# Rounding scale of h from its largest value, output scales by pairs, 1024-wide Silu and product, second half one tile sooner: a one-core attention and feed-forward kernel on Trainium2

## The chip, the core and the metric

The kernel runs on one core of one Trainium2 chip. Its five engines run side by side, each in its own program order, and meet only at semaphores: TensorE (PE: matmuls and transposes into PSUM), VectorE (DVE), ScalarE (ACT), GpSimd (POOL; it can't read PSUM) and SyncE (SP, which issues DMAs here). The metric is the device time of one execution in microseconds; less is better.

## The reference

A batch of 16 sequences of 64 tokens with 256 features goes through an attention-like layer with exponential gates (16 heads), a residual sum, and a feed-forward layer whose weights are rounded to -1, 0, 1 and whose activations are rounded to eight bits per token. The change touches the feed-forward layer and what stands just ahead of it:

```python
def rmsnorm(x):
    return x * jax.lax.rsqrt(jnp.mean(x * x, axis=-1, keepdims=True) + 1e-06)
def activation_quant(x):
    scale = 127.0 / jnp.clip(jnp.max(jnp.abs(x), axis=-1, keepdims=True), EPS, None)
    return jnp.clip(jnp.round(x * scale), -128, 127) / scale
def bitlinear(x, w):
    xn = rmsnorm(x)
    xq = activation_quant(xn)
    return jnp.einsum('bsi,oi->bso', xq, weight_quant(w))
h = jax.nn.silu(bitlinear(x, w1)) * bitlinear(x, w2)      # 1024 features
return bitlinear(h, w3)                                   # back to 256
```

So each token of h needs its largest absolute value (for the rounding), and its sum of squares (for the root mean square). The rounded integers themselves depend on the largest value alone as long as the clip of EPS isn't reached.

## The kernel before, in words

The 1024 tokens are eight tiles of 128 (TILES = 8, HALF = 4). The attention layer works in two halves of four tiles; its last chunks of scores run to about 50 us. Then the feed-forward layer goes tile by tile, i = 0 to 7, and the order on every engine is the order of the code. For the input x of that layer three groups are prepared: tiles 0 and 1, tiles 2 and 3, and tiles 4 to 7 (the second half). A group passes `statistics` (DVE: mean and variance of x1, L870 to L876), `centre_x` (ACT, L588), `largest_x` and `factors_x` (DVE, L885 to L899), `quantise_x` (DVE, ACT or POOL: x times its scale plus a constant that makes the fp16 format round to integers), `transpose_x` on PE, and an evacuation into xqT. POOL adds `inverse_root` and `scales_of_x`.

One tile i of the layer, before:

- PE: for f = 0, 1 the gates (w1q) and ups (w2q) of 512 features each, in banks 2f and 2f+1 (L1279); then `transpose_h(i - 3)` (TLAG = 3, L1251) and `down(i - 4)` (LAG = 4, L1264). In the first three tiles `keep_warm` runs matmuls on zeros (L1052), 14, 8 and 10 of them, and 2 near the end.
- ACT: a Silu for each 512 (L686), the square of h with its sum (L704), the evacuation of an even hT (L694), and the scaling of the output `otmp` (L723). In tile 7 it also rounds h of tile 6 (L715).
- DVE: the product of 512 ups with the Silu (L1009, twice), the largest value of h (L1021), the odd hT (L1000), and, from POOL's result, `clip_maximum` (L979) and `scales` (L984, L985).
- POOL: `inverse_rms` (L435, L437, L438: sum of squares to inverse root mean square, a power), `quantise_h` of the tile before (L445), `scale_out` (L452) and `add_residual(i - 4)` (L459). SP then stores the tile.

The rounding scale of h thus goes ACT square, POOL inverse root, DVE clip and reciprocal, POOL rounding. `link` marks an instruction whose result the next one of the same engine needs: the engine waits for its own semaphore. In the names of the trace D and kbd are buffers that hold the Silu and h in this part, C holds the outputs, fs and ts are small tables of one value per token and tile.

Of the kernel before, what the change touches and what calls it, by code (L numbers as in the profile page):

```python
# [24 lines left out]
F32 = mybir.dt.float32  # L25
# [3 lines left out]
X = mybir.AxisListType.X  # L29
# [32 lines left out]
LAG = 4  # L62
Y_BANK = (7, 5)
TLAG = 3
# [27 lines left out]
def build(nc, x, ctxT, vpair, wgate, bgate, lnw, w1T, w2T, w3T, cf, cb, ch, cd, out):  # L92
# [3 lines left out]
    with ctx:  # L96
# [71 lines left out]
        ts = sb("ts", [P, 13, TILES])  # L168
# [13 lines left out]
        sil = D  # L182
# [16 lines left out]
            up_done sil_ready h_ready am_ready ss_ready rn_ready qs_ready hq_ready hT_ready  # L199
            hqT_even hqT_odd down_done clip_ready os_ready o_scaled out_ready act_hq_ready last_hq_ready last_ready""".split()  # L200
# [80 lines left out]
        def _(pool):  # L281
# [149 lines left out]
            def inverse_rms(t):  # L431

                pool.wait_ge(s["ss_ready"], t + 1)
                pool.wait_ge(s["c_ready"], group_of(t) + 1)
                link(g.tensor_scalar(fs[:, 1, t:t + 1], fs[:, 0, t:t + 1], ts[:, 9, t:t + 1], RMS_EPS,  # L435
                                     ALU.mult, ALU.add))
                link(g.tensor_tensor(fs[:, 2, t:t + 1], fs[:, 1, t:t + 1], nhalf[:, 0:1], ALU.pow))  # L437
                g.tensor_tensor(fs[:, 3, t:t + 1], fs[:, 2, t:t + 1], ts[:, 8, t:t + 1], ALU.mult  # L438
                                ).then_inc(s["rn_ready"], 1)
# [8 lines left out]
            def scale_out(t):  # L448

                pool.wait_ge(s["clip_ready"], t + 1)  # L450
                pool.wait_ge(s["wmean_ready"], 3)
                g.tensor_scalar(ts[:, 10, t:t + 1], fs[:, 5, t:t + 1], wmean[:, 2:3], 1.0 / QMAX, ALU.mult, ALU.mult  # L452
                                ).then_inc(s["os_ready"], 1)

# [5 lines left out]

            for i in range(TILES + LAG):
                if i < TILES:
                    inverse_rms(i)
                if 1 <= i < TILES - 1:
                    quantise_h(i - 1)
                    scale_out(i - 1)
                if i == TILES - 1:
                    scale_out(i - 1)
                if i == TILES:
                    scale_out(i - 1)  # L470
                if i == 0:
                    scales_of_x(1)
                if i == 1:
                    inverse_root(2)
                if i == 2:
                    quantise_x(range(HALF + 2, TILES))
                    scales_of_x(2)
                if LAG <= i < TILES + LAG - 2:
                    add_residual(i - LAG)

        @block.scalar
        def _(act):
# [197 lines left out]

            for i in range(TILES + LAG):
                if i < TILES:
                    act.wait_ge(s["sx_ready"], group_of(i) + 1)
                    for f in range(2):
                        act.wait_ge(s["up_done"], 2 * i + f + 1)
                        a.activation(sil[:, f, :], bank[2 * f][:, :], ACT.Silu, scale=ts[:, 7, i:i + 1]  # L686
                                     ).then_inc(s["sil_ready"], 1)
                t = i - TLAG
                if 0 <= t < TILES and t % 2 == 0:

                    act.wait_ge(s["hT_ready"], t + 1)
                    if t >= 2:
                        act.wait_ge(s["down_done"], t - 1)
                    a.activation(hqT[:, t % 2, :], bank16[(4, 6)[t % 2]], ACT.Copy, bias=-ROUND16  # L694
                                 ).then_inc(s["hqT_even"], 1)
# [639 lines left out]
```

## Time and profile before

| | before |
|---|---|
| time, median of 3 runs | 104.71 us (103.81 to 105.97) |
| the profiled execution | 104.14 us, its span 102.4 us |
| PE busy | 85.7 us (84%) |
| DVE busy | 76.8 us (75%) |
| ACT busy | 71.1 us (69%) |
| POOL busy | 71.9 us (70%) |
| granted TensorE clock, mean | 0.95 |

The span runs from the first to the last instruction; the times are those of the profiled execution. Busy shares are means over the whole kernel. A row of a time line gives the start, the duration, and in brackets the idle time before it and what ended that. The granted clock is a share of full speed: 1.00 is 2.4 GHz, 0.50 is 1.2 GHz.

### The profile page before, as it was taken

The numbers are of one execution on the slowest core, as the hardware profiler recorded it, in microseconds if no ns is written. First come the engines' busy times: TensorE is split into PE (matmuls) and PEld (weight loads), VectorE is DVE, ScalarE is ACT, GpSimd is POOL, SyncE is SP. The second block draws the span as 40 slices with busy tenths as digits, with TensorE's granted clock in tenths as the row PEclk, the third lists the DMA queues.
The fourth block names the chain that finished last, engine by engine and source line by source line (L and its number), as shares of the span: only waits on it lengthen the run. The fifth ranks groups of instructions, "written<-read, shape, count | busy, mean of one in ns | idle before, by whom it ended". The sixth has DMA issues, their size and how long they took to land.

```text
span 102.4 us, 3227 instructions
## 1 busy us (share of the span) xinstructions
PE 85.7 (84%) x1263; PEld 51.2 (50%) x1263; DVE 76.8 (75%) x200; ACT 71.1 (69%) x136; POOL 71.9 (70%) x131
## 2 busy tenths in 40 slices
PE   5995997999999999998379999797069989969920
PEld 2333964635696687667333344342043766547610
DVE  1067799898588766796899998999395797999620
ACT  0403696996969888985878696695656699699400
POOL 7920018989999899969989974087844478988710
PEclk9999999999999999999965599999985999999999
DMA  4899992179710000000000000000000001011250
GB/s 26 288 363 356 399 403 78 24 250 367 253 19 6 3 6 3 6 6 6 0 0 0 0 0 0 0 0 0 3 6 0 0 0 51 0 51 51 68 185 12
DMA packets 6643, 8.43 MB, mean 82 GB/s; under 512 B 1484, under 2 KB 5324, under 8 KB 6628
## 3 DMA queue, kind: packets, MB, share of 16 engines
q1 hardware_dynamic: 6016, 7.80, 21.9%
q10 hardware_dynamic: 612, 0.42, 2.3%
q8 instruction: 10, 0.16, 0.7%
q14 instruction: 5, 0.04, 0.1%
HBM read 6.97 MB, written 1.25 MB: 80 GB/s over the span
## 4 chain that ended last, share of the span: by engine, by line
POOL 33%; DVE 30%; PE 17%; issue 7%; DMA 5%; ACT 4%; POOLq 0%; DVEq 0%; ACTq 0%
PE bank L1279 9%; POOL vbd L315 6%; DMA xs<-x 5%; PE bank L1052 4%; POOL hq L445 3%; DVE kbd L1009 3%; DVE st L744 3%; PE bank L1264 3%; POOL w1f L355 3%; POOL w2f L355 3%; POOL hw L376 2%; DVE q L755 2%; POOL w1f L364 2%; POOL w2f L364 2%; DVE fs L1021 2%
## 5 line engine op out<-in xcount | busy, mean ns | idle before, releaser
L1052 PE MATMUL bank<-warm 128*128 128x512 bf16 x79 | 21.0, 415 | 1.2 <-DVE warm L738 1.2
L1052 PEld LDWEIGHTS bank<-warm 128*128 128x128 bf16 x79 | 8.1, 106 | 11.7 <-issue 4.1
L1009 DVE TENSOR_TENSOR kbd<-bank,D 128x512 f32<-128x512 f32 x16 | 10.5, 686 | 4.4 <-ACT D L686 4.3
L939 DVE TENSOR_TENSOR C<-bank,D 128x512 f32<-128x512 f32 x16 | 10.3, 684 | 3.4 <-PE bank L1108 3.1
L1279 PE MATMUL bank<-w1q,xqT 128*128 128x512 bf16 x32 | 11.4, 442 | 1.8 <-ACT xqT L607 0.7
L686 ACT ACTIVATE D<-bank,ts 128x512 f32<-128x512 f32 x16 | 10.4, 680 | 1.5 <-PE bank L1279 1.2
L1279 PE MATMUL bank<-w2q,xqT 128*128 128x512 bf16 x32 | 11.2, 437 | 0.0
L1171 PE MATMUL bank<-vbd,C 128*64 128x34 f32 x256 | 9.2, 226 | 1.9 <-DVE C L939 1.9
L620 ACT ACTIVATE D<-bank 128x512 f32<-128x512 f32 x16 | 9.3, 592 | 2.1 <-PE bank L1129 1.8
L704 ACT ACTIVATE sq<-kbd 128x1024 f32<-128x1024 f32 x8 | 8.4, 1053 | 2.4 <-DVE kbd L1009 2.4
L1171 PEld LDWEIGHTS bank<-vbd,C 128*64 128x64 f32 x256 | 8.2, 137 | 3.3 <-DVE C L939 2.7
L1021 DVE TENSOR_REDUCE fs<-kbd 128x1 f32<-128x1024 f32 x8 | 9.7, 1215 | 0.0
L1108 PE MATMUL bank<-qT,kbd 32*64 32x64 f32 x512 | 9.3, 220 | 0.0
L1264 PE MATMUL bank<-w3q,hqT 128*128 128x256 bf16 x64 | 8.2, 273 | 0.9 <-DVE hqT L1000 0.9
L1108 PEld LDWEIGHTS bank<-qT,kbd 32*64 32x64 f32 x512 | 8.2, 133 | 0.5 <-issue 0.2
L435 POOL TENSOR_SCALAR fs<-fs,ts 128x1 f32<-128x1 f32 x8 | 2.1, 264 | 8.5 <-issue 5.9
L445 POOL TENSOR_SCALAR hq<-kbd,fs 128x1024 f16<-128x1024 f32 x6 | 6.7, 1119 | 0.6
L334 POOL TENSOR_SCALAR gparts<-gm 128x128 bf16<-128x128 f32 x2 | 0.6, 310 | 9.1 <-DVE gm L790 9.0
L1264 PEld LDWEIGHTS bank<-w3q,hqT 128*128 128x128 bf16 x64 | 5.8, 98 | 1.9 <-DVE hqT L1000 1.4
L744 DVE BATCH_NORM_STATS2 st<-xs 128x6 f32<-128x256 f32 x8 | 2.8, 414 | 4.7 <-DMA xs<-x 4.7
L386 POOL TENSOR_TENSOR x<-hn,xs 128x256 f32<-128x256 f32 x8 | 5.6, 721 | 1.0 <-DVE hn L861 1.0
L1279 PEld LDWEIGHTS bank<-w2q,xqT 128*128 128x128 bf16 x32 | 3.6, 111 | 5.0 <-issue 2.2
(134 smaller groups left out, 200.3 us busy)
## 6 DMA issues: line engine op xcount, KB each, us to landing
xs<-x SPq DMA_DIRECT2D x2, 512.0 KB, 6.4
kT<-ctxT SPq DMA_DIRECT2D x2, 512.0 KB, 7.5
vs<-vpair SPq DMA_DIRECT2D x2, 512.0 KB, 8.9
w1f<-w1T SPq DMA_DIRECT2D x1, 1024.0 KB, 12.2
w2f<-w2T SPq DMA_DIRECT2D x1, 1024.0 KB, 5.0
w3f<-w3T SPq DMA_DIRECT2D x1, 1024.0 KB, 8.0
out<-C SPq DMA_DIRECT2D x8, 128.0 KB, 1.7
gd<-gparts SPq DMA_DIRECT2D x2, 96.0 KB, 3.2
```

The costliest lines, as they stand in the source:

```text
L445: g.tensor_scalar(hq[:, t % 2, :], hb[:, t % 4, :], fs[:, 6, t:t + 1], ROUND16, ALU.mult, ALU.add).then_inc(s["hq_ready"], 1)
L620: a.activation(D[:, c % 3, :], bank[c % 2][:, :], ACT.Exp).then_inc(s["D_ready"], 1)
L686: a.activation(sil[:, f, :], bank[2 * f][:, :], ACT.Silu, scale=ts[:, 7, i:i + 1]).then_inc(s["sil_ready"], 1)
L704: a.activation(hsq, hb[:, i % 4, :], ACT.Square, accum_out=fs[:, 0, i:i + 1]).then_inc(s["ss_ready"], 1)
L939: v.tensor_tensor(C[:, c % 2, :], bank[2 + c % 2][:, :], D[:, c % 3, :], ALU.mult).then_inc(s["C_ready"], 1)
L1009: v.tensor_tensor(hb[:, i % 4, f * 512:(f + 1) * 512], bank[2 * f + 1][:, :], sil[:, f, :], ALU.mult).then_inc(s["h_ready"], 1)
L1021: link(v.tensor_reduce(fs[:, 4, i:i + 1], hb[:, i % 4, :], X, ALU.max, apply_absolute_value=True))
L1052: mm(bank[b][:, :], warm[:, 0:P], warm[:, :], start=True, stop=True)
L1108: last = mm(bank[2 + c % 2][h * S:(h + 1) * S, n * S:(n + 1) * S], kbd[r:r + GR, j, h, tok], qT[r:r + GR, j, tok], start=True, stop=True, ...
L1171: last = mm(bank[4 + b][b2 * S:(b2 + 1) * S, o:o + PR], C[:, c % 2, n * S:(n + 1) * S], vbd[:, vcol, :], start=True, stop=True)
L1264: last = mm(bank[Y_BANK[t % 2]][:, 0:E], hqT[:, t % 2, k * P:(k + 1) * P], w3q[:, k, :], start=(k == 0), stop=(k == JF - 1))
L1279: last = mm(bank[2 * f + n][:, :], xqT[:, i, j * P:(j + 1) * P], w[:, j, f * 512:(f + 1) * 512], start=(j == 0), stop=(j == JE - 1))
```

## The change

Four things. **The rounding scale of h** is 127 over the largest value of h, bounded below by a limit for each token that `factors_x` now computes once per group (ts 13); it needs no sum of squares. **The output scales** (inverse root, clip, weight mean) are made for two tiles at a time by POOL, in six linked small instructions on two columns. **Silu and product** are one instruction of 1024 each: banks 0 and 1 are one PSUM tensor `wide[0]` for the gates, banks 2 and 3 are `wide[1]` for the ups, PE does the gates of tile i+1 after the ups of tile i, and the Silu has a buffer of its own with two slots. **The order**: LAG and TLAG are one less, `statistics(2)`, `largest_x(2)` and `evacuate_xT` (the second half) stand one tile sooner, `largest_x(0)` stands behind the last score products, and keep_warm runs 4, 10 and 6 matmuls.

```diff
-LAG = 4
+LAG = 3
-TLAG = 3
+TLAG = 2
...
-        bank = [ctx.enter_context(nc.psum_tensor(f"bank{i}", [P, 512], F32)) for i in range(8)]
+        wide = [ctx.enter_context(nc.psum_tensor(f"wide{i}", [P, 1024], F32)) for i in range(2)]
+        bank = [wide[i // 2][:, i % 2 * 512:(i % 2 + 1) * 512] for i in range(4)]
+        bank += [ctx.enter_context(nc.psum_tensor(f"bank{i}", [P, 512], F32)) for i in range(4, 8)]
...
+            def output_scales(p):
+
+                c = slice(2 * p, 2 * p + 2)
+                pool.wait_ge(s["ss_ready"], 2 * p + 2)
+                pool.wait_ge(s["qs_ready"], 2 * p + 2)
+                link(g.tensor_tensor(fs[:, 1, c], fs[:, 0, c], ts[:, 9, c], ALU.mult))
+                link(g.tensor_scalar(fs[:, 2, c], fs[:, 1, c], 1.0, RMS_EPS, ALU.mult, ALU.add))
+                link(g.tensor_tensor(fs[:, 1, c], fs[:, 2, c], nhalf[:, 0:2], ALU.pow))
+                link(g.tensor_tensor(fs[:, 2, c], fs[:, 1, c], ts[:, 8, c], ALU.mult))
+                link(g.tensor_tensor(fs[:, 1, c], fs[:, 2, c], fs[:, 4, c], ALU.mult))
+                g.tensor_scalar(ts[:, 10, c], fs[:, 1, c], Q_EPS, wm3[:, 0:1], ALU.max, ALU.mult).then_inc(s["os_ready"], 1)
...
+            def gate_silu(i):
+
+                act.wait_ge(s["sx_ready"], group_of(i) + 1)
+                act.wait_ge(s["gate_done"], i + 1)
+                if i >= 2:
+                    act.wait_ge(s["h_ready"], i - 1)
+                a.activation(sil[:, i % 2, :], wide[0][:, :], ACT.Silu, scale=ts[:, 7, i:i + 1]
+                             ).then_inc(s["sil_ready"], 1)
...
+                dve.wait_ge(s["wscale_ready"], 2)
+                link(v.tensor_scalar(ts[:, 13, ht], invx[:, ht], wscale[:, 1:2], Q_EPS * RMS_EPS ** 0.5 * QMAX,
+                                     ALU.mult, ALU.mult))
...
-                    largest_x(0)
+            largest_x(0)
...
+            def scale_of_h(t):
+
+                link(v.tensor_reduce(fs[:, 4, t:t + 1], hb[:, t % 4, :], X, ALU.max, apply_absolute_value=True))
+                link(v.tensor_scalar(fs[:, 5, t:t + 1], fs[:, 4, t:t + 1], ts[:, 13, t:t + 1], 1.0 / QMAX,
+                                     ALU.max, ALU.mult))
+                v.reciprocal(fs[:, 6, t:t + 1], fs[:, 5, t:t + 1]).then_inc(s["qs_ready"], 1)
...
+            for i in range(TILES):
+                if i >= 4:
+                    dve.wait_ge(s["hq_ready"], i - 3)
+                    dve.wait_ge(s["ss_ready"], i - 3)
+                dve.wait_ge(s["sil_ready"], i + 1)
+                dve.wait_ge(s["up_done"], i + 1)
+                v.tensor_tensor(hb[:, i % 4, :], wide[1][:, :], sil[:, i % 2, :], ALU.mult).then_inc(s["h_ready"], 1)
+                dve.wait_ge(s["h_ready"], i + 1)
+                scale_of_h(i)
...
+            gate(0)
             for i in range(TILES):
...
+                up(i)
+                if i == 0:
                     pe.wait_ge(s["h_evac"], 2 * VBANKS)
-                    keep_warm((14, 8, 10)[i], 6)
+                    keep_warm(4, 6)
                 if i == 1:
                     transpose_x(1)
-                if i == HALF - 1:
+                if i + 1 < TILES:
+                    gate(i + 1)
+                if i < 2:
+                    keep_warm((10, 6)[i], 6)
+                if i == 2:
                     transpose_x(2)
-                transpose_h(i - TLAG)
-                down(i - LAG)
```

Three places of the order tell what moves. First POOL in the tiles 4 to 7 (fs and ts are the small tables, kbd holds h, hq its rounded form, C the outputs). One tile of before:

```order
L435 TENSOR_SCALAR fs<-fs,ts 128x1 [waits c_ready,ss_ready]
L437 TENSOR_TENSOR fs<-fs,nhalf 128x1 [waits pool_chain]
L438 TENSOR_TENSOR fs<-fs,ts 128x1 [waits pool_chain]
L445 TENSOR_SCALAR hq<-kbd,fs 128x1024 [waits hT_ready,qs_ready]
L452 TENSOR_SCALAR ts<-fs,wmean 128x1 [waits wmean_ready,clip_ready]
L459 TENSOR_TENSOR C<-C,x 128x256 [waits o_scaled]
```

and a pair of tiles now:

```order
L439 TENSOR_TENSOR fs<-fs,ts 128x2 [waits qs_ready,ss_ready]
L440 TENSOR_SCALAR fs<-fs 128x2 [waits pool_chain]
L441 TENSOR_TENSOR fs<-fs,nhalf 128x2 [waits pool_chain]
L442 TENSOR_TENSOR fs<-fs,ts 128x2 [waits pool_chain]
L443 TENSOR_TENSOR fs<-fs 128x2 [waits pool_chain]
L444 TENSOR_SCALAR ts<-fs,wm 128x2 [waits pool_chain]
L450 TENSOR_SCALAR hq<-kbd,fs 128x1024 [waits hT_ready,qs_ready]
L457 TENSOR_TENSOR C<-C,x 128x256 [waits o_scaled]
L450 TENSOR_SCALAR hq<-kbd,fs 128x1024 [waits hT_ready,qs_ready]
L457 TENSOR_TENSOR C<-C,x 128x256 [waits st_out0,o_scaled]
```

The rounding (hq) no longer follows the inverse root of its own tile, and the small instructions come once in two tiles. Second, DVE in tiles 0 and 1, before: behind tile 1's product and its scale come the statistics of the second half, then tile 2's product.

```order
L910 TENSOR_SCALAR xq<-q,ts 128x256 [waits qx_ready]
L1009 TENSOR_TENSOR kbd<-bank,D 128x512 [waits sil_ready] x2
L979 TENSOR_SCALAR fs<-fs 128x1 [waits rn_ready]
L1021 TENSOR_REDUCE fs<-kbd 128x1 [waits h_ready]
L984 RECIPROCAL fs<-fs 128x1 [waits clip_ready,dve_chain]
L985 TENSOR_SCALAR fs<-fs 128x1 [waits dve_chain]
L870 BN_STATS st<-x 128x6 [waits x1_ready] x4
L873 BN_AGGR mv<-st 128x2 [waits dve_chain]
```

and now, from the same rounding of x on:

```order
L923 TENSOR_SCALAR xq<-q,ts 128x256 [waits qx_ready,dve_chain]
L878 BN_STATS st<-x 128x6 [waits x1_ready] x4
L881 BN_AGGR mv<-st 128x2 [waits dve_chain]
L883 TENSOR_SCALAR ts<-mv 128x4 [waits dve_chain]
L1018 TENSOR_TENSOR kbd<-wide,sil 128x1024 [waits up_done,sil_ready]
L992 TENSOR_REDUCE fs<-kbd 128x1 [waits h_ready]
L993 TENSOR_SCALAR fs<-fs,ts 128x1 [waits dve_chain]
L995 RECIPROCAL fs<-fs 128x1 [waits dve_chain]
L893 TENSOR_REDUCE bank<-q 128x4 [waits centred1]
```

The statistics have moved ahead of tile 1's product, and the largest x of the second half stands right behind tile 1. Third, the last instructions of ACT, now (sq is the square of h of tile 7, C the scaled outputs of tiles 4 and 5):

```order
L689 ACTIVATE hqT<-bank 128x1024 [waits down_done,hT_ready]
L701 ACTIVATE hq<-kbd,fs 128x1024 [waits hT_ready,qs_ready]
L696 ACTIVATE sq,fs<-kbd 128x1024 [waits ss_ready,h_ready]
L709 ACTIVATE C<-bank,ts 128x256 [waits out_ready,os_ready,down_done]
L689 ACTIVATE hqT<-bank 128x1024 [waits down_done,hT_ready]
L709 ACTIVATE C<-bank,ts 128x256 [waits out_ready,os_ready,down_done]
```

Before, the square of tile 7 stood ahead of the rounding of tile 6, and the odd hT of tile 5 was DVE's to evacuate; now ACT does it, ahead of both.

## Rows read from the trace of the kernel before

**Rows 1.** Chain of waits, one tile on POOL: start us, us, engine, tile, line

```profile
85.75 0.28 POOL fs L435
...
87.01 1.12 POOL hq L445
...
88.48 0.69 POOL C L459
...
89.27 0.27 POOL fs L435
```

**Rows 2.** Time line of DVE: start us, us, line, op, out<-in, count, [idle before]

```profile
48.87 0.69 DVE L885 TENSOR_REDUCE bank<-q 128x2 f32<-128x512 f32 x1 [1.05 <-ACT q L588]
...
57.47 1.28 DVE L1009 TENSOR_TENSOR kbd<-bank,D 128x512 f32<-128x512 f32 x2
...
60.04 0.69 DVE L885 TENSOR_REDUCE bank<-q 128x2 f32<-128x512 f32 x1
...
61.57 0.63 DVE L910 TENSOR_SCALAR xq<-q,ts 128x256 f16<-128x256 f32 x2
...
65.67 1.40 DVE L870 BATCH_NORM_STATS2 st<-x 128x6 f32<-128x256 f32 x4
...
67.66 1.28 DVE L1009 TENSOR_TENSOR kbd<-bank,D 128x512 f32<-128x512 f32 x2
...
70.56 1.22 DVE L885 TENSOR_REDUCE bank<-q 128x4 f32<-128x1024 f32 x1
...
74.14 1.29 DVE L1009 TENSOR_TENSOR kbd<-bank,D 128x512 f32<-128x512 f32 x2 [1.55 <-ACT D L686]
75.35 0.68 DVE L931 TENSOR_SCALAR xqT<-bank 128x1024 bf16<-128x1024 f16 x1
```

**Rows 3.** Time line of POOL: heads weighted for head_norm(1), and x rounded

```profile
53.67 2.47 POOL L376 TENSOR_TENSOR hw<-hs,lnb 128x384 f32<-128x384 f32 x3
...
73.45 1.03 POOL L414 TENSOR_SCALAR xq<-q,ts 128x256 f16<-128x256 f32 x2
```

**Rows 4.** Time line of PE: transposes of x and h, down, gates and ups

```profile
74.62 0.61 PE L1192 MATMUL bank<-id,xq 128*128 128x128 f16 x8 [3.60 <-POOL xq L414]
...
79.33 0.61 PE L1251 MATMUL bank<-id,hq 128*128 128x128 f16 x8
79.78 1.04 PE L1264 MATMUL bank<-w3q,hqT 128*128 128x256 bf16 x8
80.66 0.59 PE L1279 MATMUL bank<-w1q,xqT 128*128 128x512 bf16 x2
...
82.38 0.61 PE L1251 MATMUL bank<-id,hq 128*128 128x128 f16 x8
```

**Rows 5.** Stretches of 0.5 us: length, PE busy (count), granted clock, DMA share, GB/s

```profile
76.00:76.50 0.50, 0.41 (x2) 0.50 0.00 0
...
79.00:79.50 0.50, 0.50 (x5) 0.82 0.00 0
```

**Rows 6.** Time line of ACT: Silu, evacuation of hT, square of h, output scaling

```profile
56.76 1.24 ACT L686 ACTIVATE D<-bank,ts 128x512 f32<-128x512 f32 x2
...
83.53 1.02 ACT L694 ACTIVATE hqT<-bank 128x1024 bf16<-128x1024 f16 x1
84.49 1.06 ACT L704 ACTIVATE sq<-kbd 128x1024 f32<-128x1024 f32 x1
...
85.55 0.46 ACT L723 ACTIVATE C<-bank,ts 128x256 f32<-128x256 f32 x1
85.91 1.25 ACT L686 ACTIVATE D<-bank,ts 128x512 f32<-128x512 f32 x2
```

**Rows 7.** Time line of DVE: last product and last instruction

```profile
90.20 1.29 DVE L1009 TENSOR_TENSOR kbd<-bank,D 128x512 f32<-128x512 f32 x2
...
97.98 0.48 DVE L1042 SCALAR_TENSOR_TENSOR C<-bank,ts,x 128x256 f32<-128x256 f32 x1 [0.48 <-PE bank L1264]
```

More of the change, by code:

```diff
@@ L477, in _ @@
                     scales_of_x(2)
+                if i % 2 == 0 and 2 <= i <= TILES:
+                    output_scales(i // 2 - 1)
+                if i < TILES - 2:
+                    quantise_h(i)
+                if i == 0:
+                    scales_of_x(1)
+                    inverse_root(2)
                 if LAG <= i < TILES + LAG - 2:
@@ L679, in _ @@
             centre_x(1)
-            for i in range(TILES + LAG):
[L682 to L695, printed above, removed]
+            def gate_silu(i):
[5 more added lines that the diff above has]
+                             ).then_inc(s["sil_ready"], 1)
@@ new lines, in quantise_h, with scale_output @@
+            def quantise_h(t):
+                act.wait_ge(s["qs_ready"], t + 1)
+                act.wait_ge(s["hT_ready"], t - 1)
+                a.activation(hq[:, t % 2, :], hb[:, t % 4, :], ACT.Copy, scale=fs[:, 6, t:t + 1], bias=ROUND16
+                             ).then_inc(s["act_hq_ready"], 1)
+            def scale_output(t):
+                act.wait_ge(s["down_done"], t + 1)
+                act.wait_ge(s["os_ready"], t // 2 + 1)
+                if t >= 2:
+                    act.wait_ge(s["out_ready"], t - 1)
+                a.activation(otmp[:, t % 2, :], bank[Y_BANK[t % 2]][:, 0:E], ACT.Copy, scale=ts[:, 10, t:t + 1]
+                             ).then_inc(s["o_scaled"], 1)
@@ L1252, in transpose_h, with gates_or_ups, gate, up @@
                 last.then_inc(s["hT_ready"], 1)
+            def gates_or_ups(i, n):
+                for f in range(2):
+                    for j in range(JE):
+                        last = mm(wide[n][:, f * 512:(f + 1) * 512], xqT[:, i, j * P:(j + 1) * P],
+                                  (w1q, w2q)[n][:, j, f * 512:(f + 1) * 512], start=(j == 0), stop=(j == JE - 1))
+                return last
+            def gate(i):
+                if i in (0, 2, HALF):
+                    pe.wait_ge(s[("xqTa_ready", "xqTb_ready", "xqT1_ready")[group_of(i)]], 1)
+                if i == 0:
+                    pe.wait_ge(s["C_ready"], CHUNKS)
+                    pe.wait_ge(s["wq_ready"], 4)
+                else:
+                    pe.wait_ge(s["sil_ready"], i)
+                gates_or_ups(i, 0).then_inc(s["gate_done"], 1)
+            def up(i):
+                if i:
+                    pe.wait_ge(s["h_ready"], i)
+                gates_or_ups(i, 1).then_inc(s["up_done"], 1)
             def down(t):
-                if t < 0:
-                    return
                 pe.wait_ge(s[("hqT_even", "hqT_odd")[t % 2]], t // 2 + 1)
```

152 lines of the change are left out of this document (44 added, 108 removed).

## The prediction

> **What bounds the kernel now.** I read the page's busy shares and clock line first, then the chain of waits, then the time lines of the engines from 48 us on. No engine is busy throughout, so an average says little: the feed-forward part, from about 53 us to the end, has two stretches with different limits, and the change touches only this part and the instructions just ahead of it.
>
> *Tiles 4 to 7, from 76 us.* The chain of waits runs through POOL almost without a break [rows 1]. One tile costs POOL 3.52 us (85.75 to 89.27): three small linked instructions that turn ACT's sum of squares into the inverse root mean square (85.75 to 87.01, 1.26 us), the rounding of h (1.12), the output scale (0.26) and the residual (0.69), with some 0.2 us of issue between them. The reader should see that every piece is POOL's, that the first piece stands ahead of the rounding only because before's rounding scale needs the inverse root, and that the pattern repeats from tile to tile.
>
> *Tiles 0 to 3.* Here the time lies in preparing the second half of the tokens. On DVE [rows 2] the statistics of tiles 4 to 7 stand at 65.67 to 67.66, behind the whole of tile 1; the largest value of x at 70.56, behind tile 2's product and maximum; tile 3's product at 74.14; and xqT of the second half is evacuated at 75.35. PE waits 3.60 us for the last rounded x, which POOL gives at 73.45 to 74.5 behind an h tile [rows 3, 4], and when it starts again its clock falls to half: the granted clock is 0.50 in 76.0 to 76.5 and still 0.82 on the way up in 79.0 to 79.5 [rows 5].
>
> **The change, part by part.**
>
> *The front.* The largest value of x of tiles 0 and 1 stood ahead of the last two score products and made DVE wait 1.05 us for ACT (48.87 [rows 2]). Behind them it lets the products start up to 1.1 us sooner and the preparation of tile 0 perhaps 0.3 us sooner. I cost this at nothing: the first product of h (57.47) stands behind head_norm(1), and that waits for POOL's hw, which POOL works off without a gap until 56.14 [rows 3]; POOL is the cover. The first Silu also becomes one instruction of 1024: ACT's first 512 started at 56.76 [rows 6], so one whole Silu ends at 57.8 if ACT is no earlier. Bounds for the first product: 57.4 to 57.9; I take 57.5.
>
> *Wide Silu and product.* Nothing in the trace is a 1024-wide Silu. Lower bound: the 1024-wide evacuation on ACT, 1.02; upper: the pair of 512, 1.25 [rows 6]. I take 1.1, nearest the evacuation, which also reads PSUM. The product: the pair takes 1.28 to 1.29 [rows 2], one instruction between 1.20 and 1.29; I take 1.22. What is saved (0.1 per engine and tile) is paid back by waiting for a whole Silu instead of a half, which hides while gate and Silu of the next tile run ahead of its ups.
>
> *DVE per tile.* Product plus maximum are 2.57 us (57.47 to 60.04 [rows 2]); the two linked small instructions of scale_of_h take 0.2 each, like the factors in 60.04 to 61.57. So 2.97 us per tile, and 0.65 more where DVE evacuates hT: what leaves (the clip, a reciprocal and a scaling) about equals what comes. On DVE the change saves nothing; it takes a wait out.
>
> *Second half, sooner.* From 57.5: tile 0 with its scale 2.97 (60.45); largest x and factors 1.53 plus the new limit 0.2 (62.2); rounding of tiles 2 and 3, 0.6 (62.75); the statistics 1.99 (64.7), where before they ended at 67.66: 2.9 us sooner, paid for by tile 1's product, now at 64.7 instead of 62.56. Tile 1 with scale: 67.7. Then the largest x of the second half, which also needs ACT's four centrings; ACT does those behind an evacuation and Silu 2, so 67.7 to 68.4. It takes 2.05 with its factors (before: 70.56 to about 72.6): 69.8 to 70.5. The rounding, shared by ACT and POOL, takes 1.03 on POOL [rows 3] and no longer stands behind an h tile; PE's transposes start at 70.8 to 71.5, before at 74.62 [rows 4]. PE has then been idle for 3.0 us from about 68, so I keep one fall of the clock like before's in the forecast. Tile 2's product 70.0 to 70.5, its scale to 73.2, the xqT evacuation 0.6, tile 3's product at 73.2 to 74.2: 0 to 0.9 us sooner.
>
> *Tile 4.* Before, its gates could start only at 76.0, behind xqT. Now xqT is there at 73.9. PE then does gate(4) 0.86, transposes 0.45, down(0) 0.88, up(4) 0.86 (79.33 to 79.78 for the transposes, 79.78 to 80.66 for a down, 80.66 to 82.38 for gates and ups together [rows 4]); two of these at half clock add 1.0 to 1.7. DVE alone would come at 73.8 + 2.97 + 0.65 = 77.4. I take product 4 at 77.8, its end at 79.0.
>
> *Tiles 5 to 7.* POOL now needs per pair two roundings (2.3), two residuals (1.6) and six linked small instructions: 1.26 for three with one power among them, 0.3 each for the others, 2.1. Together 6.0, 3.0 per tile instead of 3.52, and none of it ahead of the rounding but by its place in the queue. PE needs 1.72 + 0.45 + 0.88 = 3.05, DVE 2.97 or 3.62, ACT 1.05 (Silu) + 1.06 + 0.36 + 0.96 in every second tile [rows 6], 2.95. The four engines are thus close to level, and DVE with PE set the pace: 3.05 + 3.6 + 3.0 = 9.65 for three tiles. Product 7 ends at 88.6; before, at 91.49 (90.20 + 1.29 [rows 7]).
>
> *The end.* Before, from product 7 to the end of the last scaled output (97.98 + 0.48): 7.0 us. Now DVE alone would be quick (maximum and scale 1.65, rounding 0.75), but ACT has in this order the evacuation of tile 5 (0.96), the rounding of tile 6 (1.1, like POOL's), the square of tile 7 (1.06) and the scaling of tile 4 (0.36). It starts them at about 88.1 and ends at 91.6. POOL follows with the residual of tile 4 (0.7), the last pair's output scales (2.1, behind the square) and the residual of tile 5 (0.7): 95.2; the last instruction of DVE waits for that residual and ends at 95.7. So 7.1 us: nothing gained at the end, and ACT and POOL take over there from DVE.
>
> *Sum.* 98.46 - 95.7 = 2.75 us: 1.9 by the end of product 4 (before, 91.49 - 3 x 3.52 = 80.9; now 79.0), 0.9 in tiles 5 to 7, nothing in the end. The profiled execution took 104.14 us, of which 3.9 lie behind the last DVE instruction in the span and 1.7 outside it; both stay. 104.14 - 2.75 = 101.4. That execution is 0.6 below the median of 104.71, within the three runs' 103.81 to 105.97; I forecast 101.5 beside it.
>
> **A row against this change.** The feed-forward loop loses 14 of its 34 keep-warm matmuls, two of them in the last tiles. The rows show what that risks: PE was idle for 3.60 us, and its clock then stood at half from before 76.0 to about 79.2 [rows 4, 5]. At half clock a tile costs PE about 5.8 instead of 3.05 us. The Trainium skill, "TensorE: Matmul & The Clock Gate", section "Why this matters for your kernels", says the same: idle gaps between matmul bursts make throughput fall in the middle of a kernel. [...]
>
> **Rivals.**
> *No fall of the clock at all.* PE's waits become shorter. Then product 3 starts at 73.2, product 4 at 76.8 (DVE's bound), and 9.65 plus 7.1 behind it give 3.8 us: 100.3. Against it: 3.0 us of idle PE remain.
> *A second fall, at the end.* Between down(4) and the transposes of tile 6 PE has nothing for 1.6 to 2 us and no keep-warm there. A half clock as long as before's, some 3.4 us, adds at most 1.7 us, of which POOL's residual covers 0.9; with the first fall in its worst place, another 0.5 goes. Gain 1.4 to 1.9: 102.5.
> *The preparation doesn't come sooner.* ACT's queue (two weight layouts, an evacuation and Silu 2 ahead of the centring) is late, and each microsecond is lost again at tile 4. Two late: 0.75 gained, 103.4. For it: nothing on ACT can overtake that queue. Against: Silu 0 ends by 58, and what follows it up to the centring (a Silu, a square, the two layouts, an evacuation) is some 6 us of work, while the centring is wanted at 64.7.
> *Slower.* The clock stays at half through tiles 4 to 7, as it did in 76.0 to 76.5 [rows 5]. PE then sets the pace with 5.8 us per tile instead of 3.2, 2.6 more each. It decides from the second slow tile: one costs what the change gives, two are even slower, four give 104.14 - 2.75 + 10.4 = 111.8, two 106.6. Against it: PE is busy in each of these tiles, and in before the clock rose again under the same load at 79.
>
> **The numbers.** Likeliest, 101.5 (own range 100.9 to 102.2): 0.50. No fall: 0.15. Second fall: 0.18. Preparation late: 0.10. Slower: 0.07. Leaving out the slower case and the outer edge of the late one, the range is 100.1 to 103.6; it holds the bounds of Silu (0.2), of the first product (0.5) and of tile 4 (1.0). About 2% is what a measurement of this kernel can tell from no change: 102.6 beside the median, 102.1 beside the profiled run. Of the likeliest 0.43 lies below, with all of the no-fall case and a fifth of the second fall: faster 0.62. The rest of these and the late case: same 0.33; slower 0.05.
>
> **What the profile will show.** Right: statistics of the second half on DVE done by about 65, PE's transposes of x by 71.5; products 4 to 7 at 3.0 to 3.6 us each; in the chain of waits POOL no longer unbroken in tiles 4 to 6, but ACT and POOL at the end; about 7 us from product 7 to the last DVE instruction. Wrong: a granted clock of 0.5 after 85; product 3 after 74.5; DVE's product or maximum above 1.3 us; POOL's six small instructions above 2.5 us, which would leave POOL the bound.

## The result, and the profile after

| | before | after |
|---|---|---|
| time, median of 4 runs | 104.26 us (103.68 to 105.97) | 100.65 us (99.42 to 101.73) |
| the profiled execution | 104.14 us, span 102.4 us | 99.42 us, span 97.6 us |
| busy, PE / DVE / ACT / POOL | 85.7 / 76.8 / 71.1 / 71.9 us | 82.5 / 75.6 / 70.0 / 68.6 us |

The ratio is 0.957 (95% interval 0.948 to 0.967): faster, as forecast. It is formed from runs near each kernel's shortest, which for after are 99.42 and 99.72; of the other two, 101.73 has a span 2.1 us longer and a lower mean clock (0.923 against 0.947), while 101.58 has the same clock, a span 1.0 longer, and 2.98 us instead of 1.82 outside the span. The median stands 0.85 us below the forecast of 101.5, and these two shortest runs 1.8 to 2.1 us below it, under the low end of the range (100.1).

First DVE, by which the forecast was made, in the time line of after (columns as in [rows 2]), and one Silu from ACT's:

```profile
57.81 1.22 DVE L1018 TENSOR_TENSOR kbd<-wide,sil 128x1024 f32<-128x1024 f32 x1 [0.34 <-ACT sil L681]
...
62.84 1.39 DVE L878 BATCH_NORM_STATS2 st<-x 128x6 f32<-128x256 f32 x4
...
64.82 1.22 DVE L1018 TENSOR_TENSOR kbd<-wide,sil 128x1024 f32<-128x1024 f32 x1
...
67.92 1.23 DVE L893 TENSOR_REDUCE bank<-q 128x4 f32<-128x1024 f32 x1 [0.18 <-ACT q L582]
...
73.56 1.22 DVE L1018 TENSOR_TENSOR kbd<-wide,sil 128x1024 f32<-128x1024 f32 x1
...
77.06 1.23 DVE L1018 TENSOR_TENSOR kbd<-wide,sil 128x1024 f32<-128x1024 f32 x1
...
80.11 1.23 DVE L1018 TENSOR_TENSOR kbd<-wide,sil 128x1024 f32<-128x1024 f32 x1
...
83.56 1.22 DVE L1018 TENSOR_TENSOR kbd<-wide,sil 128x1024 f32<-128x1024 f32 x1
...
86.49 1.23 DVE L1018 TENSOR_TENSOR kbd<-wide,sil 128x1024 f32<-128x1024 f32 x1
...
94.78 0.48 DVE L1040 SCALAR_TENSOR_TENSOR C<-bank,ts,x 128x256 f32<-128x256 f32 x1 [0.43 <-PE bank L1282]
```

```profile
58.97 1.11 ACT L681 ACTIVATE sil<-wide,ts 128x1024 f32<-128x1024 f32 x1 [1.19 <-PE wide L1254]
```

These rows answer [rows 2, 7]. The statistics of the second half now begin at 62.84 instead of 65.67; products 4 to 7 follow at 3.05, 3.45 and 2.93 us; from product 7's end (87.72) to the end of the last instruction (95.26) it is 7.54 us, before 6.97.

PE's time line answers [rows 4]:

```profile
71.24 0.61 PE L1190 MATMUL bank<-id,xq 128*128 128x128 f16 x8 [3.12 <-POOL xq L417]
...
73.70 1.04 PE L1254 MATMUL wide<-w1q,xqT 128*128 128x512 bf16 x4 [0.55 <-DVE xqT L944]
...
89.40 0.62 PE L1247 MATMUL bank<-id,hq 128*128 128x128 f16 x8 [2.01 <-ACT hq L701]
...
91.72 3.02 PE L1282 MATMUL bank<-w3q,hqT 128*128 128x256 bf16 x16
```

The transposes of x start 3.4 us sooner than before (74.62), and PE has waited almost as long for them (3.12 us against 3.60). What followed differs. Here are stretches of 1 us (length, PE busy, granted clock, DMA share, GB/s), to be set against [rows 5]:

```profile
73.00:74.00 1.00, 0.45 (x3) 1.00 0.00 0
74.00:75.00 1.00, 1.00 (x12) 1.00 0.06 16
...
91.00:92.00 1.00, 1.00 (x11) 0.50 0.08 16
```

In this execution the clock did not fall behind the wait in the middle; it fell behind the one of 2.01 us near the end, and the sixteen matmuls of the last two downs took 3.02 us there. In the trace of before, with the clock up, it is 2.00:

```profile
95.94 2.00 PE L1264 MATMUL bank<-w3q,hqT 128*128 128x256 bf16 x16
```

POOL's time line, answering [rows 1, 3]:

```profile
70.06 1.03 POOL L417 TENSOR_SCALAR xq<-q,ts 128x256 f16<-128x256 f32 x2 [1.10 <-DVE ts L907]
...
90.82 0.72 POOL L457 TENSOR_TENSOR C<-C,x 128x256 f32<-128x256 f32 x1 [2.62 <-ACT C L709]
91.50 0.20 POOL L439 TENSOR_TENSOR fs<-fs,ts 128x2 f32<-128x2 f32 x1
...
93.43 0.30 POOL L444 TENSOR_SCALAR ts<-fs,wm 128x2 f32<-128x2 f32 x1
93.69 0.72 POOL L457 TENSOR_TENSOR C<-C,x 128x256 f32<-128x256 f32 x1
```

POOL is no longer the pace of tiles 4 to 7: it waits 2.62 us at their end, for ACT. Its six small instructions (91.50 to 93.73) hold the output of tile 6, and the residual of tile 5 ends at 94.41, as forecast. The very last instruction of DVE, though, starts at 94.78 and is released by PE: in this execution the downs at half clock end a little behind POOL.

**Where the 4.72 us between the two profiled executions lie.** Up to the end of product 4 (80.94 before, 78.29 after) 2.65; tiles 5 to 7 1.12; the end to the last DVE instruction -0.57; behind that instruction, in the span, 1.60 (3.94 before, 2.34 after); outside the span -0.08. The 1.60 was not in the forecast at all.

### The profile page after: what moved, and what is told of

It reads as the page before. It is cut to its first block, busy times and chain, and to the rows that moved or that the text cites. A ratio compares the mean times of both kernels' runs of the same rounds, so it can differ in the third digit from the quotient of the medians.

```text
span 97.6 us, 3163 instructions
## 1 busy us (share of the span) xinstructions
PE 82.5 (85%) x1249; PEld 50.8 (52%) x1249; DVE 75.6 (77%) x186; ACT 70.0 (72%) x129; POOL 68.6 (70%) x124
## 3 DMA queue, kind: packets, MB, share of 16 engines
HBM read 6.97 MB, written 1.25 MB: 84 GB/s over the span
## 4 chain that ended last, share of the span: by engine, by line
DVE 30%; POOL 24%; PE 18%; ACT 11%; issue 8%; DMA 5%; ACTq 0%; POOLq 0%; DVEq 0%
PE wide L1254 7%; PE bank L1282 7%; POOL vbd L318 6%; DMA xs<-x 5%; ACT q L582 3%; DVE st L752 3%; PE bank L1247 3%; POOL w1f L358 3%; POOL w2f L358 3%; DVE bank L893 3%; POOL hw L379 3%; DVE kbd L1018 3%; DVE fs L992 3%; POOL w2f L367 3%; POOL w1f L367 3%
## 5 line engine op out<-in xcount | busy, mean ns | idle before, releaser
L952 DVE TENSOR_TENSOR C<-wide,D 128x512 f32<-128x512 f32 x16 | 10.3, 685 | 4.2 <-PE wide L1106 3.9
L681 ACT ACTIVATE sil<-wide,ts 128x1024 f32<-128x1024 f32 x8 | 8.9, 1109 | 3.6 <-PE wide L1254 2.4
L1254 PE MATMUL wide<-w1q,xqT 128*128 128x512 bf16 x32 | 9.1, 411 | 2.2 <-DVE xqT L917 0.7
L614 ACT ACTIVATE D<-wide 128x512 f32<-128x512 f32 x16 | 9.3, 592 | 2.0 <-PE wide L1127 1.7
L1018 DVE TENSOR_TENSOR kbd<-wide,sil 128x1024 f32<-128x1024 f32 x8 | 9.8, 1222 | 0.5 <-ACT sil L681 0.3
L1106 PE MATMUL wide<-qT,kbd 32*64 32x64 f32 x512 | 9.3, 220 | 0.0
L1254 PE MATMUL wide<-w2q,xqT 128*128 128x512 bf16 x32 | 9.0, 407 | 0.0
L1106 PEld LDWEIGHTS wide<-qT,kbd 32*64 32x64 f32 x512 | 8.2, 133 | 0.5 <-issue 0.2
L1247 PE MATMUL bank<-id,hq 128*128 128x128 f16 x64 | 5.3, 231 | 2.0 <-ACT hq L701 2.0
L1247 PEld LDWEIGHTS bank<-id,hq 128*128 128x128 f16 x64 | 4.5, 105 | 3.6 <-ACT hq L701 2.3
```

What stands on the lines that cost most here:

```text
L614: a.activation(D[:, c % 3, :], bank[c % 2][:, :], ACT.Exp).then_inc(s["D_ready"], 1)
L681: a.activation(sil[:, i % 2, :], wide[0][:, :], ACT.Silu, scale=ts[:, 7, i:i + 1]).then_inc(s["sil_ready"], 1)
L952: v.tensor_tensor(C[:, c % 2, :], bank[2 + c % 2][:, :], D[:, c % 3, :], ALU.mult).then_inc(s["C_ready"], 1)
L1018: v.tensor_tensor(hb[:, i % 4, :], wide[1][:, :], sil[:, i % 2, :], ALU.mult).then_inc(s["h_ready"], 1)
L1106: last = mm(bank[2 + c % 2][h * S:(h + 1) * S, n * S:(n + 1) * S], kbd[r:r + GR, j, h, tok], qT[r:r + GR, j, tok], start=True, stop=True, ...
L1247: last = tr(bank16[(4, 6)[t % 2]][:, k * P:(k + 1) * P], hq[:, t % 2, k * P:(k + 1) * P], id16[:, :])
```

## The experiments

Two questions are open: what the sooner preparation is worth without the clock, and where the 1.6 us behind the last instruction come from. Besides, several of the smaller parts are undone alone. Each run has its own rival theories, named in the text ahead of its result. Every ratio below is against runs of before on the same chip (medians 103.52, 104.01 and 103.44 us in the three sessions).

### The same two programs once more: before_again, after_again

No edit.

> The kernel before, unchanged, once more. In its first profile 3.94 us lay behind the last DVE instruction, in the changed kernel's 2.34, so 1.6 of the 4.7 us between the two profiled executions are in the last store. Theory A (chance of one execution): here the stretch behind the last DVE instruction is anywhere from 2.3 to 4, and the gain that belongs to the change is about 3.2 us. Theory B (the store's length hangs on the kernel): it is 3.9 again. Both: product 7 of h ends at 91 to 92, the clock falls to 0.5 once, in 75 to 80; ratio 1.00.

> The changed kernel, unchanged, once more. In its profile the clock did not fall after PE's 3.1 us of idling at 71, and fell at 90.8 behind 2.0 us of idling. Theory A: the place of the falls differs between executions and sets most of the spread of its times (99.4 to 101.7), so here another fall may show, with product 4 to 7 later by up to 1.7 us. Theory B: same falls, product 7 ends at 87.7 within 0.2. Behind the last DVE instruction: A anywhere from 2.3 to 4, B 2.3. Ratio 0.95 to 0.97.

Measured: before_again 104.74 us (104.18 to 105.61), 1.015 (1.009 to 1.022) against the other copy of the same program. So two loads of one program can differ by 1.5%, and a difference of that size proves nothing by itself. Its trace repeats the first one: 3.95 us behind the last DVE instruction.

after_again 101.01 us (100.00 to 101.86), 0.975 (0.968 to 0.981). Its profiled execution is one of 101.86 us. Its time line of PE, then of DVE, then a stretch of 1 us:

```profile
71.57 1.01 PE L1190 MATMUL bank<-id,xq 128*128 128x128 f16 x8 [3.12 <-POOL xq L417]
...
74.93 1.91 PE L1254 MATMUL wide<-w1q,xqT 128*128 128x512 bf16 x4
```

```profile
75.24 1.23 DVE L1018 TENSOR_TENSOR kbd<-wide,sil 128x1024 f32<-128x1024 f32 x1 [1.27 <-PE wide L1254]
...
79.48 1.23 DVE L1018 TENSOR_TENSOR kbd<-wide,sil 128x1024 f32<-128x1024 f32 x1 [0.72 <-POOL hq L450]
```

```profile
73.00:74.00 1.00, 1.00 (x7) 0.50 0.00 0
```

The same wait of 3.12 us, and this time the clock fell: four matmuls take 1.91 us instead of 1.04, DVE waits 1.27 us for PE at product 3, and product 4 starts 2.4 us later than in after, of which 0.33 stood already at the first product (58.14 against 57.81). The fall in the middle thus costs 2.1 us in an execution that has it. At the end this execution has no fall, although PE waited 2.02 us there, and from product 7's end to the last end it is 7.28 us.

### The clock held up: warm_tail, warm_both

warm_tail has eight keep-warm matmuls in the wait at the end; warm_both has them and thirteen more in the wait ahead of the transposes of x:

```diff
                 if i == 2:
+                    keep_warm(13, 6)
                     transpose_x(2)
...
+            keep_warm(8, 0)
             transpose_h(TILES - 2)
```

> The changed kernel with 8 matmuls on zeros where PE idles 2.0 us ahead of the transposes of tile 6. Theory A (the fall of the clock at the end costs little, since POOL's output scales and residual hold the last instruction): clock 1.00 to the end, the last two downs in 0.9 us each instead of 1.5, the last DVE instruction ends at 94.9 instead of 95.3: 0.3 us. Theory B (PE sets the end): about 1 us less, last DVE instruction at 94.2.

> The changed kernel with 13 matmuls on zeros in PE's idle stretch ahead of the transposes of the second half of x (3.1 us idle at 68 to 71) and 8 ahead of the transposes of tile 6. Theory A (the idle stretch brings the clock down in some executions, and that is the difference between the two profiles of the changed kernel, product 4 at 77.1 or 79.5): no granted clock of 0.5 between 60 and the last down, product 4 at 77.1 to 77.5 as in the execution without the fall, last DVE instruction's end at 94.8 to 95.3, times about 99.5 without the upper cluster at 101 to 102. Theory B (the falls come from something else): clock 0.5 again after 70, product 4 at 79 or later.

Measured: warm_tail 100.58 us (100.30 to 102.25), 0.974 (0.968 to 0.979); its profiled execution has the fall in the middle and none at the end. From product 7's end to the last end it is 7.30 us, against 7.54 in after and 7.28 in after_again, which has no fall there either: the fall at the end costs about 0.24.

warm_both 99.86 us (99.64 to 99.91), 0.965 (0.960 to 0.969). All six runs lie within 0.27 us; those of after within 2.3 us and those of after_again within 1.9. The later versions with the clock held up spread by 0.5 to 1.7 us, so not all of the spread is this fall. Its shortest run is not below that of after (99.42), but its median is 0.8 to 1.2 us below theirs. The ratios to before (0.957 and 0.975 for the two sets of after, 0.965 here) don't separate them, so what it shows is the fall taken away, not a faster best case. PE, then DVE:

```profile
68.24 2.97 PE L1050 MATMUL bank<-warm 128*128 128x512 bf16 x13
71.52 0.61 PE L1190 MATMUL bank<-id,xq 128*128 128x128 f16 x8 [0.31 <-POOL xq L417]
```

```profile
77.34 1.23 DVE L1018 TENSOR_TENSOR kbd<-wide,sil 128x1024 f32<-128x1024 f32 x1
...
94.15 0.48 DVE L1040 SCALAR_TENSOR_TENSOR C<-bank,ts,x 128x256 f32<-128x256 f32 x1 [1.80 <-POOL ts L444]
94.79 0.48 DVE L1040 SCALAR_TENSOR_TENSOR C<-bank,ts,x 128x256 f32<-128x256 f32 x1 [0.16 <-POOL C L457]
```

From the first product (58.09) to product 4 it is 19.25 us, exactly as in after; with the clock up it is DVE that sets this stretch. And with the clock up the last two outputs still wait for POOL, for the output scale and then for the residual: POOL holds the end, and PE's clock is nearly free there.

### The preparation one tile later: prep_late, prep_late_warm

All of the change but the sooner second half; prep_late_warm holds the clock up with 18 and 7 keep-warm matmuls around the transposes of x, and 8 at the end. On DVE (the other engines accordingly):

```diff
                     quantise_x(range(2, HALF))
-                    statistics(2)
                 if i == 1:
+                    statistics(2)
+                if i == 2:
                     largest_x(2)
                     factors_x(2)
-                if i == 2:
+                if i == 3:
                     evacuate_xT()
```

> The changed kernel with the preparation of tiles 4 to 7 one tile later on every engine, as in the kernel before: statistics behind tile 1, largest x behind tile 2, xqT evacuated behind tile 3. Theory A (the sooner preparation carries about half of the gain): product 3 at 72.7, but gates of tile 4 only at 76.3 and product 4 at 78.6 where the changed kernel has 77.1, so 1.5 us later to the end: about 1.5% above the changed kernel, ratio 0.97 to 0.98. Theory B (POOL's relief carries all of it, the later preparation hides): product 4 later by less than 0.4, ratio as the changed kernel.

> As prep_late (preparation of tiles 4 to 7 one tile later), with 18 and 7 matmuls on zeros in PE's idle stretches of 4.3 and 1.9 us around the transposes of x, and 8 near the end, so that the clock stays up. prep_late had product 4 at 82.6 and was 4 us above the changed kernel, with the clock at half in 75 to 81. Theory A (1.5 us of that is the order itself, the rest the longer idling and the clock): product 4 at 78.6 to 79.0, 1.5 us behind warm_both. Theory B (the order itself costs it all): product 4 at 81 or later with the clock at full.

Measured: prep_late 105.27 us (105.04 to 106.30), 1.021 (1.015 to 1.027); the other load of before in the same session, before_again, was at 1.015, so that it is slower than before isn't shown, but its gain is gone. prep_late_warm 103.18 us (102.92 to 103.38), 0.997 (0.991 to 1.003). Clock held up in both, the late version takes 3.3 us more than warm_both. PE in prep_late_warm, then DVE:

```profile
77.19 1.04 PE L1256 MATMUL wide<-w1q,xqT 128*128 128x512 bf16 x4 [0.35 <-DVE xqT L945]
78.06 0.61 PE L1249 MATMUL bank<-id,hq 128*128 128x128 f16 x8
78.51 1.04 PE L1284 MATMUL bank<-w3q,hqT 128*128 128x256 bf16 x8
79.38 1.03 PE L1256 MATMUL wide<-w2q,xqT 128*128 128x512 bf16 x4
```

```profile
71.41 1.23 DVE L894 TENSOR_REDUCE bank<-q 128x4 f32<-128x1024 f32 x1 [0.66 <-ACT q L583]
...
80.55 1.23 DVE L1019 TENSOR_TENSOR kbd<-wide,sil 128x1024 f32<-128x1024 f32 x1 [1.14 <-ACT sq L697]
```

The gates of tile 4 wait for xqT, and behind them in PE's queue stand the transposes, the down and only then the ups that product 4 needs. From those gates to product 4 it is 3.36 us here (77.19 to 80.55) and in warm_both (73.98 to 77.34), so the 3.2 us by which the gates are late reach product 4 whole, and everything behind it is as in warm_both: from product 7's end to the last end 7.28 us, against 7.27. So in the changed order the net gain hangs on the sooner preparation: without it nothing is left that can be told from two loads of one program. In prep_late, with waits of 4.31 and 1.86 us on PE, product 4 is at 82.60: the fallen clock costs another 2.05 us, the price seen in after_again. Both theories of prep_late had product 4 too early (78.6 at most); in prep_late_warm it came between the two, 79.0 and 81.

### What stands behind the last instruction: before_shift

Before's trace, DMA by queue, at 98.4 to 100.2 us (queue: packets, MB, share of 16 engines; q1 carries the stores):

```profile
q1 hardware_dynamic: 414, 0.38, 63.4%
q8 instruction: 1, 0.02, 4.2%
...
out<-C SPq DMA_DIRECT2D x2, 128.0 KB, 3.5
```

and at 100.2 to 102.4 us:

```profile
q1 hardware_dynamic: 18, 0.02, 3.3%
```

While the last stores move, a packet of 16 KB of instructions is fetched on one of the DMA engines; 414 packets of the stores are done by 100.2, and 18 trickle in behind it. Those stores take 3.5 us to land, where the median is 1.7. In after the last instruction fetch is at 91.8; an earlier store, for which nobody waits, takes 2.7 us to land there, and the last 432 packets have moved by 96.8 with no instructions among them. SP's wait for the last store, in before and then in after (total, times, longest):

```profile
SPq L278 <- DMA out<-C: 3.0, 1, 3.0
```

```profile
SPq L281 <- DMA out<-C: 1.4, 1, 1.4
```

That is the 1.6 us between these two executions. If the fetch depends on how far an engine has come in its program, more instructions ahead of the feed-forward part move it. before_shift does only that: 22 keep-warm matmuls of 512 columns become 88 of 128.

```diff
-            keep_warm(22, 6)
+            for _ in range(88):
+                mm(bank[6][:, 0:P], warm[:, 0:P], warm[:, 0:P], start=True, stop=True)
```

> The kernel before with the first 22 keep-warm matmuls of 512 columns cut into 88 of 128 columns: same columns, 66 more matmul pairs in PE's program. In both profiles of before, a fetch of instructions (queue 8, one packet of 16 KB, at 99.0) falls on the last stores, a trickle of 18 packets of the stores lands until 101.5, and 3.95 us lie behind the last DVE instruction; in the profiles of the changed kernel the fetch lies at 91.5 to 93.5 and 2.3 to 2.6 us remain. Theory A (the fetch delays one DMA engine and so the last store): here the fetch falls at another time, the trickle is gone from the end, 2.3 to 2.6 us lie behind the last DVE instruction, and the time is 1.3 to 1.6 us below before. Theory B (the crowding of the last three stores does it): 3.9 us again. Both: DVE's products at the same times as before.

Its DMA queues at 98 to 100.9 us, and SP's wait:

```profile
q1 hardware_dynamic: 432, 0.39, 41.2%
```

```profile
SPq L278 <- DMA out<-C: 1.4, 1, 1.4
```

In the trace the theory holds: the last fetch is at 86.0, the last DVE instruction ends at 98.62 (before 98.46), and 2.28 us lie behind it instead of 3.94; the execution took 102.78 us. In the times it does not show: 103.35 us (102.78 to 104.93), 0.998 (0.992 to 1.005). The runs of before beside it go from 102.58 to 106.07, and no trace tells whether the short ones have the fetch elsewhere. It would fit that runs of before with the mean clock of its trace (0.949 to 0.950) have spans from 100.8 to 103.3 us, but this isn't shown. Shown, by the traces, is that the profiled executions differ by 1.6 us for this reason; how much of the difference of the medians it makes stays open.

### The smaller parts, each undone with the clock held up

**wait_sum_warm** gives POOL's rounding back its wait for the sum of squares, though it uses none:

```diff
             def quantise_h(t):
+                pool.wait_ge(s["ss_ready"], t + 1)
                 pool.wait_ge(s["qs_ready"], t + 1)
```

> warm_both with one wait more: POOL's rounding of h of a tile waits for that tile's sum of squares, as the rounding in the kernel before had to, though nothing is computed from it there. Theory A (what the change gives in tiles 4 to 7 is POOL's work and its place in the queue, not the wait for ACT's square by itself): rounding up to 1 us later in a tile, hidden since PE wants it later; products 4 to 7 within 0.3 us of warm_both. Theory B (the wait was the price): each tile about 0.5 us longer, product 7 at 88.5 or later, time 1.5 to 2 us above warm_both.

100.09 us (99.63 to 100.49), 0.967 (0.960 to 0.974); products 4 and 7 at 77.08 and 86.50, 19.25 and 28.67 us behind the first, in warm_both 19.25 and 28.68. The wait alone costs nothing in this order. If the new rounding scale gains anything in these tiles, it is then by the three POOL instructions that no longer stand ahead of the rounding; that is argued, not shown.

**scales_each_warm** makes the output scales for each tile, ahead of its rounding:

```diff
-                c = slice(2 * p, 2 * p + 2)
+                c = slice(p, p + 1)
...
-                if i % 2 == 0 and 2 <= i <= TILES:
-                    output_scales(i // 2 - 1)
+                if i < TILES:
+                    output_scales(i)
```

> warm_both with POOL's six small instructions for one tile at a time, ahead of the rounding of the same tile, as the three small ones stood in the kernel before. Theory A (POOL's work per tile, 2.0 + 1.2 + 0.75 = 4.0 us, becomes the bound again in tiles 4 to 7, as its 3.52 were in before): products 4 to 7 in steps that come to 4.0, product 7 about 2 us later, time 2 to 3 us above warm_both. Theory B (the roundings come early enough to hide it): less than 0.5 us.

107.01 us (106.22 to 107.92), 1.039 (1.030 to 1.047). Steps between products 4 to 7 are 3.68, 3.45 and 4.00 us instead of 3.05, 3.45 and 2.93: 1.7 in all, and the end grows from 7.27 to 8.22: together about what was expected. But 4.1 us are lost ahead of that (product 4 at 81.44 instead of 77.34), and nearly all of it is the experiment's own: in it `scales_of_x(1)` stands behind the inverse root of the second half, and ACT's Silu of tile 2 waits for it.

```profile
67.53 1.11 ACT L682 ACTIVATE sil<-wide,ts 128x1024 f32<-128x1024 f32 x1 [3.03 <-POOL ts L408]
68.55 1.69 ACT L583 ACTIVATE q<-x,ts 128x256 f32<-128x256 f32 x4
```

The centrings stand behind that Silu, so the whole second half is late. Only the steps of tiles 4 to 7 say something about pairs.

**halves_warm** splits Silu and product into two of 512:

```diff
-                v.tensor_tensor(hb[:, i % 4, :], wide[1][:, :], sil[:, i % 2, :], ALU.mult).then_inc(s["h_ready"], 1)
+                for f in range(2):
+                    c = slice(f * 512, (f + 1) * 512)
+                    last = v.tensor_tensor(hb[:, i % 4, c], bank[2 + f][:, :], sil[:, i % 2, c], ALU.mult)
+                last.then_inc(s["h_ready"], 1)
```

> warm_both with the Silu and the product as two instructions of 512 each, in the same order. Theory A (joining saves only what two instructions cost beside one, 0.07 us on DVE and 0.15 on ACT per tile): product 7 ends 0.3 to 0.6 us later than in warm_both, time 0.3 to 0.6 above. Theory B (joining is neutral or hurts since the halves could flow): no difference or a gain.

100.41 us (100.16 to 100.80), 0.977 (0.971 to 0.983). From the first product to the last 29.07 us instead of 28.68: 0.4 us, at 1.29 instead of 1.22 for the product of a tile.

**front_old_warm** puts `largest_x(0)` back ahead of the last score products:

```diff
                     statistics(0)
-            largest_x(0)
+                    largest_x(0)
```

> warm_both with the largest x of tiles 0 and 1 ahead of the last two score products again. Theory A (the front gave nothing, POOL's hw holds head_norm and ACT's queue the first Silu): first product at 57.8 to 58.1 as in warm_both, same time within 0.3. Theory B (the front sets the first Silu): first product and all behind it 0.3 to 0.5 us later.

100.53 us (99.67 to 100.87), 0.975 (0.968 to 0.983), and 0.970 (0.966 to 0.975) for end_dve, which has the new front, on the same chip: 0.8 us of median, with intervals that overlap. In the traces DVE waits 1.05 us for ACT again, PE waits 1.92 us ahead of the last score products and is still at them when x of the first tiles is ready. The first product comes at 59.10, 1.08 later than in end_dve; 0.34 of this stands already at 46.5, ahead of the edit. The other 0.7 is not shown to be the front's. Here are the last score products and a stretch of 0.5 us of PE, in front_old_warm and then in before, which has the old front too:

```profile
50.67 1.93 PE L1169 MATMUL bank<-vbd,C 128*64 128x34 f32 x32 [1.92 <-DVE C L952]
51.00:51.50 0.50, 0.50 (x14) 0.50 0.00 0
```

```profile
50.21 1.26 PE L1171 MATMUL bank<-vbd,C 128*64 128x34 f32 x32 [1.89 <-DVE C L939]
51.00:51.50 0.50, 0.50 (x17) 1.00 0.00 0
```

Behind nearly the same wait the clock had fallen in one execution and not in the other. The score products at half clock took 0.67 us longer, nearly the whole of it, and the first product of before came at 57.47. Whether the old front's longer wait makes this fall more frequent, and so the median longer, was not tested.

**end_dve** lets DVE make the outputs of tiles 5 to 7 in one instruction each, as it does those of 6 and 7, and puts the output scales of the last pair ahead of the residual of tile 4:

```diff
+                if i == TILES - 1:
+                    output_scales(TILES // 2 - 1)
...
-                if LAG <= i < TILES + LAG - 2:
+                if LAG <= i < TILES + LAG - 3:
                     add_residual(i - LAG)
...
             quantise_last_h(TILES - 1)
+            last_output(TILES - 3)
             evacuate_hT(TILES - 1)
```

> warm_both with another end: DVE makes the outputs of tiles 5, 6 and 7 in one instruction each into a buffer of their own, POOL makes the last output scales ahead of the residual of tile 4. Theory A (at the end POOL's queue holds the last instruction: residual of tile 4, six small instructions, residual of tile 5): output scales ready at 92.7 instead of 94.0, the last DVE instruction starts right behind the last down (93.9) and ends at 94.4 instead of 95.3; span 0.8 us shorter, 97.0, time about 99.0. Theory B (PE and ACT hold the end anyway): less than 0.3 us.

99.70 us (99.43 to 100.01), 0.970 (0.966 to 0.975), and a span of 97.8 us, as warm_both. DVE, then POOL, then SP's DMA queue:

```profile
94.19 0.48 DVE L1040 SCALAR_TENSOR_TENSOR fin<-bank,ts,x 128x256 f32<-128x256 f32 x1 [0.39 <-PE bank L1291]
```

```profile
93.17 0.73 POOL L459 TENSOR_TENSOR C<-C,x 128x256 f32<-128x256 f32 x1
```

```profile
88.75 5.51 SPq L281 DMA_DIRECT2D out<-C  x2
94.31 1.68 SPq L281 DMA_DIRECT2D out<-fin  x3
```

From product 7's end to the last instruction it is 6.45 us instead of 7.27, so POOL did hold the end; but the 0.8 us were given back. The residual of tile 4 now ends at 93.90, SP stores in the order of the tiles, and all three stores behind it are issued from 94.31 on; 3.13 us lie behind the last instruction instead of 2.53, and the span stays. A better end would have to bring store 4 forward as well; this was not tried.

## Why the prediction was right or wrong

**The prices held.** The whole Silu took 1.11 us (1.1 taken), the product 1.22 (1.22), DVE's tile step 2.93 to 3.05 and 3.45 with an evacuation (2.97 and 3.62), the six small POOL instructions 2.2 (2.1). Statistics were done at 64.9 (64.7), transposes of x at 71.24 (70.8 to 71.5), product 3 at 73.56 (73.2 to 74.2), the first product at 57.81 (57.4 to 57.9). Tiles 5 to 7 took 9.43 us from product end to product end (9.65), and ACT and POOL took the end over nearly as written, 7.54 us (7.1; 7.27 with the clock up). One sum is off by a little: the first rival's own terms (product 4 at 76.8, then 9.65 and 7.1) give 3.7 us and 100.4, not 3.8 and 100.3.

**The step that failed most: "3.9 lie behind the last DVE instruction in the span and 1.7 outside it; both stay".** The 1.7 stayed (1.8). The 3.9 became 2.3 to 2.6 in every trace of the changed order that keeps its end (after, after_again, warm_both, prep_late_warm). The prediction gives no reason for carrying it over. Before's own trace held the clue: a median of 1.7 us from issue to landing, and SP's last wait of 3.0. Of the 2.0 us between the 101.4 summed for this execution and its 99.42, this term is 1.6; the last DVE instruction itself ended at 95.26, forecast 95.7.

**The fall of the clock in the middle was put into the likeliest case.** It is in some executions of the same program and not in others, behind the same wait of 3.12 us. Where it came, product 4 was 2.1 us later, more than the 1.0 to 1.7 by which I had priced PE; where it stayed away, product 4 came at 77.06, DVE's bound (77.4 in the working, 76.8 for the rival). So the likeliest case and the first rival were two courses of one kernel, and a single number could fit only one of them. That after_again's profiled execution, 101.86 us, lies near the 101.4 summed is luck: its last DVE instruction ended 1.7 us later than forecast, and its stretch behind that was 1.4 shorter. In the changed order PE waits without keep-warm. The Trainium skill, "TensorE: Matmul & The Clock Gate", "Why this matters for your kernels", warns of lost throughput behind such gaps; after_again agrees (1.91 instead of 1.04 us), after does not, and warm_both shows that the gap can be filled. The second fall, my rival with 0.18 and one of the signs of being wrong, came in the profiled execution. It cost 0.24, where I had up to 1.7 less the 0.9 that POOL's residual covers: POOL's output scales and residual together cover more.

**The gain was split too finely.** 1.9 by tile 4 and 0.9 behind came out at 2.65 and 1.12. The rival of a late preparation said that each microsecond is lost again at tile 4, and prep_late_warm bears it out, 3.2 of 3.2: transposes and a down stand between gates and ups. The front was costed at nothing; after's first product came at 57.81, before's at 57.47, and front_old_warm, where the clock had fallen ahead of it, shows no more than that DVE and PE can also be what the first product waits for.

**What stays open.** The medians of after lie 3.6 and 2.5 us below those of before beside them (100.65 against 104.26, 101.01 against 103.52), about the forecast 3.2. The first ratio alone would give about 4.5. What the clock, the instruction fetch and the 1.5% between two loads each make of the difference of the medians is not told apart. LAG and TLAG, the bounded rounding scale itself and the smaller counts of keep_warm in the first three tiles were not undone alone.

## What to carry to other kernels

Before a stretch is carried over as a constant, say what it consists of: in before, part of the time behind the last instruction was a store held up by something else. Where a change leaves PE idle for some microseconds, expect executions with and without a fall of the clock, price both, and try keep-warm matmuls in the gap. Of a moved preparation, count what stands in the consumer's queue between the first instruction that needs it and the one that sets the path.

## What the runs showed of the hardware

A fetch of 16 KB of instructions shares the DMA engines with the stores: where it fell on the last stores (both traces of before), 18 packets landed late and SP waited 3.0 and 3.1 us instead of 1.4 (before_shift). The granted clock behind equal waits is not the same from one execution to the next: 3.12 us idle was followed by 0.50 in one and by 1.00 in the other, 2.0 us likewise. With thirteen matmuls on zeros in the first of these gaps and eight in the second, the granted clock of warm_both stayed at 1.00 from 59 us to its last matmul, and its six times lay within 0.27 us. Two loads of one program differed by 1.5%.
